# Recurrent attention on eight cores: gates divided by the denominator on GpSimd, products kept in PSUM, two output tiles in turns

### Which function is being tuned?

```python
x = x + 0.5 * ffn(layernorm(x))
x = x + attn(layernorm(x))
x = x + 0.5 * ffn(layernorm(x))

# ffn: xr, xk are mixes of a token and the one before it
r = sigmoid(xr @ Wr.T); k = xk @ Wk.T
ffn = r * (square(relu(k)) @ Wv.T)

# attn: k, v, r from three mixes; per head (16 heads of 64) a scan over the tokens
eu = exp(u + k)
num = sa + eu * v
den = sb + max(sum(eu), 1e-6)
sa = ew * sa + exp(k) * v
sb = ew * sb + sum(exp(k))
attn = (sigmoid(r) * num / den) @ Wo.T
```

### Which lines change?

GpSimd adds 1 to tanh(R) and multiplies it by the reciprocal of the denominator, which now lies in SBUF in the buffer `ztm`. ScalarE writes tanh(R) to SBUF, into the X buffer of this phase's K mix, instead of back to PSUM. VectorE writes exp(K)·V, then the numerator, in place of V in PSUM, and g is one multiplication of that by the gate. V and R chunks are filled with R running ahead by two chunks. The eight mixes for the next phase's K, made before between the scans, come after them; four of the next phase's second mixes come within its K stage. The denominator is finished before the first product with V. The first two output tiles are computed together, six rows of g each and then the last two. In the prologue SyncE issues the three constants ahead of x, GpSimd issues weights in another order, and ScalarE norms a tile while the one before is transposed. The statistics of x in phase 0 move from the last four to the first four chunks.

```diff
+def vr_fill():
+    order = ["r0", "r1"]
+    for j in range(8):
+        order.append(f"v{j}")
+        if j < 6:
+            order.append(f"r{j + 2}")
+    return order
+VR = vr_fill()
...
+    def slot_no(p, m):
+        return (mix_no(p) + m + attn_no(p)) % 3
     def xslot(p, m):
-        return X[(mix_no(p) + m) % 3][:].rearrange("p (cc t) -> p cc t", cc=8)
+        return X[slot_no(p, m)][:].rearrange("p (cc t) -> p cc t", cc=8)
+    def gate(p, j):
+        o = BLK * (j % 4)
+        return X[slot_no(p, 0)][:].bitcast(F32)[:, o:o + BLK]
+    rden = ztm[0][:].bitcast(F32)
+    def vbank(p, j):
+        return bank(fill_no(p) + 8 + VR.index(f"v{j}"))
+    def rbank(p, j):
+        return bank(fill_no(p) + 8 + VR.index(f"r{j}"))
...
+            def o_pair(f, t, cc):
+                a = gj(cc)[:, 128 * t:128 * (t + 1)]
+                t_.matmul(bank(f), a, w3["wot"][:, cc, 0:512],
+                          start=cc == 0, stop=cc == 7)
+                return t_.matmul(bank(f + 1), a, w3["wot"][:, cc, 512:1024],
+                                 start=cc == 0, stop=cc == 7)
             k_stage(p, "wkt")
-            for j in range(8):
-                chunk(p, 1, "wvt", j, f0 + 2 * j).then_inc(sAv, 1)
-                if j == 0:
+            for i, name in enumerate(VR):
+                j = int(name[1])
+                if name[0] == "v":
+                    chunk(p, 1, "wvt", j, f0 + i).then_inc(sAv, 1)
+                else:
+                    chunk(p, 2, "wrt", j, f0 + i).then_inc(sAr, 1)
+                if i == 0:
                     t_.wait_ge(vE, 7 * (ai + 1))
                     if ai > 0:
-                        t_.wait_ge(vNr, 8 * ai)
+                        t_.wait_ge(vDs, 4 * ai)
                     t_.matmul(D[:], two[:], S[:, 0:BLK], start=True,
                               stop=True).then_inc(sDm, 1)
-                chunk(p, 2, "wrt", j, f0 + 2 * j + 1).then_inc(sAr, 1)
-            for t in range(4):
-                c = slice(128 * t, 128 * (t + 1))
-                token_tile(p, t, f0 + 16 + 2 * t, lambda cc: gj(cc)[:, c],
-                           "wot",
-                           (vG, 8 * ai) if t == 0 else None).then_inc(sO, 1)
+            for ccs in (range(0, 6), range(6, 8)):
+                for t in range(2):
+                    f = f0 + 16 + 2 * t
+                    if ccs[0] == 0:
+                        bank_free(f)
+                        bank_free(f + 1)
+                    for cc in ccs:
+                        weight_ready(p, "wot", cc)
+                        t_.wait_ge(vG, 8 * ai + cc + 1)
+                        last = o_pair(f, t, cc)
+                    if ccs[-1] == 7:
+                        last.then_inc(sO, 1)
+            for t in range(2, 4):
+                f = f0 + 16 + 2 * t
+                bank_free(f)
+                bank_free(f + 1)
+                for cc in range(8):
+                    last = o_pair(f, t, cc)
+                last.then_inc(sO, 1)
...
+                if late_mixes(p) and j < 4:
+                    mix(p, 1, 4 + j)
...
                 mix(p, 2, j)
-            def gate(j):
-                v.wait_ge(vNr, 8 * ai + j + 1)
-                v.wait_ge(aTa, 8 * ai + j + 1)
-                v.scalar_tensor_tensor(gj(j), bank(f0 + 2 * j + 1), 1.0, ek(j),
-                                       ALU.add, ALU.mult).then_inc(vG, 1)
+                if late_mixes(p) and j < 4:
+                    mix(p, 1, 4 + j)
+            cb = scar[s][:, 8:9]
+            v.wait_ge(sDm, ai + 1)
+            v.tensor_copy(S[:, 0:1], cb)
+            v.tensor_tensor_scan(sy, ewb, D[:], cb, ALU.mult,
+                                 ALU.add).then_inc(vDs, 1)
+            v.tensor_scalar(rden, D[:], eu, 2e-6, ALU.mult,
+                            ALU.max).then_inc(vDs, 1)
+            v.wait_ge(vDs, 4 * ai + 2)
+            v.tensor_copy(cb, S[:, BLK:BLK + 1])
+            v.tensor_add(rden, rden, sx).then_inc(vDs, 1)
+            v.wait_ge(vDs, 4 * ai + 3)
+            v.reciprocal(rden, rden).then_inc(vDs, 1)
+            def gated(j):
+                v.wait_ge(gQ, 8 * ai + j + 1)
+                v.wait_ge(vNu, 8 * ai + j + 1)
+                v.tensor_mul(gj(j), vbank(p, j), gate(p, j)).then_inc(vG, 1)
+            def ekv(j):
+                v.wait_ge(sAv, 8 * ai + j + 1)
+                v.tensor_mul(vbank(p, j), ek(j), vbank(p, j)).then_inc(vEv, 1)
+            ekv(0)
             for j in range(8):
-                v.wait_ge(sAv, 8 * ai + j + 1)
-                if j == 0:
-                    v.wait_ge(vE, 7 * ai + 7)
-                v.tensor_mul(ek(j), ek(j), bank(f0 + 2 * j)).then_inc(vEv, 1)
-                if j == 0:
-                    cb = scar[s][:, 8:9]
-                    v.wait_ge(sDm, ai + 1)
-                    v.tensor_copy(S[:, 0:1], cb)
-                    v.tensor_tensor_scan(sy, ewb, D[:], cb, ALU.mult,
-                                         ALU.add).then_inc(vDs, 1)
-                    mix(q, 0, j)
-                    v.wait_ge(vDs, 4 * ai + 1)
-                    v.tensor_scalar(D[:], D[:], eu, 2e-6, ALU.mult,
-                                    ALU.max).then_inc(vDs, 1)
-                    v.tensor_copy(cb, S[:, BLK:BLK + 1])
-                    v.wait_ge(vDs, 4 * ai + 2)
-                    v.tensor_add(D[:], D[:], sx).then_inc(vDs, 1)
-                    v.wait_ge(vDs, 4 * ai + 3)
-                    v.reciprocal(D[:], D[:]).then_inc(vDs, 1)
-                    v.wait_ge(vDs, 4 * ai + 4)
-                else:
-                    mix(q, 0, j)
+                n = vbank(p, j)
+                if j > 0:
                     v.wait_ge(vNu, 8 * ai + j)
                 cj = scar[s][:, j:j + 1]
                 v.tensor_copy(S[:, 0:1], cj)
+                if j > 0:
+                    gated(j - 1)
                 v.wait_ge(vEv, 8 * ai + j + 1)
-                v.tensor_tensor_scan(sy, ewb, ek(j), cj, ALU.mult,
+                v.tensor_tensor_scan(sy, ewb, n, cj, ALU.mult,
                                      ALU.add).then_inc(vSc, 1)
-                if j > 0:
-                    gate(j - 1)
+                if j < 7:
+                    ekv(j + 1)
                 v.wait_ge(vSc, 8 * ai + j + 1)
                 v.tensor_copy(cj, S[:, BLK:BLK + 1])
-                v.scalar_tensor_tensor(ek(j), ek(j), eu, sx, ALU.mult,
+                v.scalar_tensor_tensor(n, n, eu, sx, ALU.mult,
                                        ALU.add).then_inc(vNu, 1)
-                v.wait_ge(vNu, 8 * ai + j + 1)
-                v.tensor_mul(ek(j), ek(j), D[:]).then_inc(vNr, 1)
-            gate(7)
+            gated(7)
+            mix(q, 0, 0)
+            mix(q, 0, 1)
             for t in range(4):
-                mix(q, 1, 2 * t)
                 v.wait_ge(sO, 4 * ai + t + 1)
                 v.tensor_add(rtile(p, t), rtile(p, t),
                              banks(f0 + 16 + 2 * t)).then_inc(vR, 1)
-                mix(q, 1, 2 * t + 1)
-                stats(nx, t)
+                if t < 3:
+                    mix(q, 0, 2 * t + 2)
+                    mix(q, 0, 2 * t + 3)
+                if t > 0:
+                    stats(nx, t - 1)
+            stats(nx, 3)
+            for cc in range(4):
+                mix(q, 1, cc)
...
-        s_.dma_start(sml[:], sml_d).then_inc(sC, 16)
-        s_.dma_start(idb[:], idf_d).then_inc(sC, 16)
-        s_.dma_start(two[:], two_d).then_inc(sC, 16)
...
             for j in range(8):
-                mu_z(q, 0, j)
                 s_.wait_ge(sAr, 8 * ai + j + 1)
-                r = bank(f0 + 9 + 2 * j)
-                s_.activation(r, r, AF.Tanh, scale=0.5).then_inc(aTa, 1)
+                if j >= 4:
+                    s_.wait_ge(vG, 8 * ai + j - 3)
+                s_.activation(gate(p, j), rbank(p, j), AF.Tanh,
+                              scale=0.5).then_inc(aTa, 1)
             for cc in range(8):
+                mu_z(q, 0, cc)
+            for cc in range(4):
                 mu_z(q, 1, cc)
             norm(nx, 0)
             norm(nx, 1)
-        for t in range(4):
-            norm(0, t)
-            evict_z(0, t)
+            for cc in range(4, 8):
+                mu_z(q, 1, cc)
+        norm(0, 0)
+        norm(0, 1)
+        evict_z(0, 0)
+        norm(0, 2)
+        evict_z(0, 1)
+        norm(0, 3)
+        evict_z(0, 2)
+        evict_z(0, 3)
...
-        g.wait_ge(sLoad[0][1], 16)
...
+        g.wait_ge(sLoad[0][0], 16)
+        weight("fwkt", 0, 8)
+        g.wait_ge(sC, 16 * 3)
+        for t in range(4):
+            rstd(0, t)
+        weight("fwrt", 0, 8)
+        weight("fwvt", 0, 8)
+        for t in range(4):
+            rstd(1, t)
+        for nm in WNAMES[3:]:
+            weight(nm, 0, 8)
+        for p in range(NPH):
+            if is_attn(p):
+                ai = attn_no(p)
+                for j in range(8):
+                    g.wait_ge(aTa, 8 * ai + j + 1)
```

(79 more changed lines are left out.)

### What did one profiled run look like?

The page is one execution under the profiler, slowest core; times in us unless marked ns, Lnnn a source line. Parts: engine busy times, 40 slices in busy tenths (PEclk is TensorE's granted clock), DMA queues, the critical chain, the costliest instruction groups (busy, mean ns, idle before and its releaser), DMA issues.

```text
span 1352.7 us, 19264 instructions; the slowest of 8 cores (1343.0 to 1352.7 us)
## 1 busy us (share of the span) xinstructions
PE 1209.8 (89%) x5904; PEld 551.6 (41%) x5904; DVE 1007.5 (74%) x1579; ACT 695.5 (51%) x1012; POOL 143.2 (11%) x348
## 2 busy tenths in 40 slices
PE   1899878799999988889999997988999998796998
PEld 1344334244444433334444442433444444342443
DVE  2667898966666799895667689897666678989653
ACT  4756536365576634437655763524666565363531
POOL 5520000011010101000110100101001100010100
PEclk9999999899999998989999998998999999898999
DMA  7993000003200000001230000000212000000011
GB/s 142 195 166 61 1 1 1 1 1 125 94 32 0 2 1 1 0 1 47 79 126 1 1 1 1 1 0 1 94 71 87 0 1 1 1 1 1 1 63 63
DMA packets 17811, 49.59 MB, mean 37 GB/s; under 512 B 2224, under 2 KB 2352, under 8 KB 17712
## 3 DMA queue, kind: packets, MB, share of 16 engines
q0 software_dynamic: 8064, 14.68, 7.2%
q1 hardware_dynamic: 9216, 33.56, 7.1%
q10 hardware_dynamic: 432, 0.12, 0.0%
HBM read 46.26 MB, written 16.78 MB: 47 GB/s over the span
## 4 chain that ended last, share of the span: by engine, by line
PE 61%; DVE 19%; issue 9%; ACT 5%; DMA 3%; POOL 2%; DVEq 1%; ACTq 0%; POOLq 0%
PE G L277 20%; PE G L279 20%; PE G L262 19%; DVE S L453 6%; DVE E L459 3%; DVE E L429 3%; PE Tp L244 3%; DMA fwvt_s<-fwvt 3%; DVE D L445 2%; ACT ztm L503 2%; ACT X L533 1%; ACT E L557 1%; DVE E L422 1%; DMA two_s<-two 1%; DVE small L458 1%
## 5 line engine op out<-in xcount | busy, mean ns | idle before, releaser
L367 DVE SCALAR_TENSOR_TENSOR X<-zfm,small,X 128x512 bf16<-128x512 bf16 x448 | 323.7, 745 | 49.1 <-ACT X L533 48.7
L533 ACT ACTIVATE X<-zfm,sml_s 128x512 bf16<-128x512 bf16 x448 | 293.1, 711 | 0.0
L262 PE MATMUL G<-X,fwkt_s 128*128 128x512 bf16 x1024 | 234.5, 382 | 3.6 <-DVE X L367 3.0
L503 ACT ACTIVATE ztm<-R,small 128x1024 bf16<-128x1024 f32 x96 | 118.7, 1237 | 161.1 <-POOL small L645 161.1
L277 PE MATMUL G<-fwvt_s,E 128*128 128x512 bf16 x512 | 195.1, 381 | 1.0 <-DMA fwvt_s<-fwvt 1.0
L279 PE MATMUL G<-fwvt_s,E 128*128 128x512 bf16 x512 | 194.9, 381 | 0.0
L279 PE MATMUL G<-fwrt_s,X 128*128 128x512 bf16 x512 | 194.1, 379 | 0.0
L277 PE MATMUL G<-fwrt_s,X 128*128 128x512 bf16 x512 | 194.0, 379 | 0.0
L262 PE MATMUL G<-X,wrt_s 128*128 128x512 bf16 x512 | 131.4, 403 | 48.4 <-DVE E L422 48.4
L386 DVE SCALAR_TENSOR_TENSOR E<-E,G 128x1024 f32<-128x1024 f32 x64 | 78.1, 1220 | 101.6 <-PE G L279 101.4
L262 PEld LDWEIGHTS G<-X,fwkt_s 128*128 128x128 bf16 x1024 | 98.8, 98 | 118.1 <-issue 9.0
(11 more groups left out here) (55 smaller groups left out, 1267.1 us busy)
## 6 DMA issues: line engine op xcount, KB each, us to landing
R<-x SPq DMA_DIRECT2D x32, 512.0 KB, 3.6
out<-R SPq DMA_DIRECT2D x32, 512.0 KB, 2.7
fwkt_s<-fwkt POOLq DMA_DIRECT2D x8, 256.0 KB, 5.6
fwrt_s<-fwrt POOLq DMA_DIRECT2D x8, 256.0 KB, 20.6
fwvt_s<-fwvt POOLq DMA_DIRECT2D x8, 256.0 KB, 30.4
wkt_s<-wkt POOLq DMA_DIRECT2D x8, 256.0 KB, 15.9
wvt_s<-wvt POOLq DMA_DIRECT2D x8, 256.0 KB, 24.6
wrt_s<-wrt POOLq DMA_DIRECT2D x8, 256.0 KB, 33.3
```

The lines of the kernel that those rows point to most:

```text
L262: last = t_.matmul(bank(f), w3[name][:, j, 128 * cc:128 * (cc + 1)], x[:, cc, :], start=cc == 0, stop=cc == 7)
L367: v.scalar_tensor_tensor(x, z3[seq_of(p)][:, cc, 0:BLK], omu_ap(p, m, cc), x, ALU.mult, ALU.add).then_inc(vX, 1)
L503: s_.activation(ztm[n % 2][:], rtile(p, t), AF.Identity, bias=rn[n % 4][:, 1:2], scale=rn[n % 4][:, 0:1]).then_inc(aN, 1)
L533: s_.activation(xslot(p, m)[:, cc, :], z3[seq_of(p)][:, cc, 1:BLK + 1], AF.Identity, scale=mu_ap(p, m, cc)).then_inc(aM, 1)
```

### How long did it take before?

| what | value |
|---|---|
| runs | 1356.55, 1356.36, 1354.86 us |
| profiled execution | 1354.22 us; span of its slowest core 1352.7 us |
| TensorE matmul busy | 1209.8 us, 89% |
| VectorE busy | 1007.5 us, 74% |
| ScalarE busy | 695.5 us, 51% |
| GpSimd busy | 143.2 us, 11% |
| granted clock of that core | 0.971 of full speed |
| constants landed | 11.25 us; first K matmul 31.01 us |
| first attention phase: first matmul on the last g, then first K matmul of the next phase | 192.94 us, 203.89 us |
| second attention phase: the same two | 267.03 us, 279.67 us |

### What was expected?

VectorE was taken as the limit in the scan part of attention phases. Four pairs of phases (4.5 and 10.5 us) give 60 us, the prologue 3: 1356 - 63 = 1293 us; expected 1295, between 1272 and 1322 us.

### Faster or slower?

The edit saved 4.8% of the run time.

The kernel after takes 1291.35 us (median of four runs) where the kernel before takes 1356.45 us: 0.952 of the time, 95% interval 0.9498 to 0.9542. One disturbed run on either side, 1434.35 and 1440.76 us, is left out of the ratio; the other three of the kernel after lie between 1289.86 and 1291.46 us. The profiled execution's span is 1289.9 us against 1352.7 us, 62.8 us less.

The account below looks back on a forecast made before the run.

Parts of the forecast that it names:

- The round: VectorE's scans in an attention phase: without the reciprocal product (0.61 us) and a mix (0.73 us), 4.61 us becomes about 3.4.
- the last g would come 9 us earlier: End of an attention phase's scans: eight rounds each save 1.2 us, about 9.5 us per phase.
- the open term: GpSimd's price for its two operations at 512 elements, shown by no row; both must fit within a 3.4 us round.
- The way to slower: GpSimd takes 5 us for both operations: 13 us more per phase, 104 us in eight, about 1397 us; slower had chance 0.08.
- nearly one output tile less: Behind the last g of an attention phase: nearly one output tile less of work stays there; no separate time given.
- the K stage would become longer: Between two attention phases: VectorE nearly full, second norm waiting, four more ScalarE products before the exponentials; 4.5 us net remains.
- 4.5 us were counted between two attentions: Attention phase followed by another attention: net saving of 4.5 us from about 9.5 us, as its K stage becomes longer.
- 10.5 us ahead of an ffn: Attention phase followed by an ffn: saving of 10.5 us, as VectorE has slack there.
- The prologue: Start of the kernel: earlier constants and less serial ScalarE work may give 3 us, part given back by ffn weights' DMA.

### Why was the prediction right?

**The main cause.** The time fell from 1356.45 to 1291.35 us above all because the product with the reciprocal of the denominator left VectorE, whose loop of scans held up TensorE, and went to GpSimd. With that product alone put back on VectorE (the 1 + tanh folded into its gate product, GpSimd without gates), and all else as changed, the kernel took 1334.68 us, 43.3 of the 65.1 us. Its round of scans rose from 3.46 to 4.06 us. Counted from the first V or R matmul of an attention phase to the first V or R (or ffn R) matmul of the next phase, the eight attention phases of a core took 595.1 us before, 537.8 us after and 581.9 us with the product put back (medians of the eight cores): within the change as it stands, the product is worth 44.1 us, against the 57.2 us by which the change shortened the same phases. On the slowest cores it is 48.2 of 60.7 us. Eight rounds of 0.60 us in eight phases make 38 us of it.

**The round.** The prediction took 0.61 us for the product and 0.73 us for a mix with a short copy off a round of 4.61 us and said about 3.4 us; it was 3.46 us. It said the last g would come 9 us earlier; in the first attention phase it started at 180.97 instead of 192.10 us, 11.1 us earlier, of which 2.1 us are the prologue's. But only the product's share is shown to be a gain. Moving the mixes shortened the round and moved their work behind it: with the mixes back between the scans (and the gates in E, and ScalarE's products in the earlier order) the kernel took 1284.75 us, less than the 1291.35 us with the mixes outside. Their place in the round cost 0.35 us, not the 0.66 us that they take by themselves, since they fill waits of VectorE on its own results; behind the last g their absence let the next phase's statistics come earlier, and the output tiles and K stages took 4.8 us less per phase, against 4.2 us more in the V and R stage.

**GpSimd.** This was the open term: both operations had to fit in 3.4 us. They take 1.49 and 1.27 us, a gate every 2.87 us, and VectorE never waited for one: each of the 64 gates was ready 2.08 to 5.67 us before its use. The way to slower, 5 us for a gate, did not come.

**The work behind the last g.** The prediction counted nearly one output tile less there. With the tiles one after the other again the kernel took 1306.55 us; its eight phases lasted 16.7 us longer, 2.1 us each. The size is right, the way goes through VectorE: it waited 2.35 us for the second tile, ahead of the additions and statistics on which the next norms depend. TensorE's matmuls there started every 0.43 us, at a granted clock of 0.50 of full speed (1.2 of 2.4 GHz), after it had waited 2.87 and 1.90 us for the last two g; later ones came every 0.21 us at 1.00.

**What was given back.** The prediction said that the K stage would become longer, because VectorE's statistics come late for the second norm and four more products of ScalarE stand behind that norm. Both show. The eight K stages grew from 131.3 to 164.8 us in all, 33.5 us, on the slowest cores. Before, the second norm started 0.8 to 1.3 us ahead of the first K matmul and the first exponential 2.0 us behind it; after, the norm started 3.4 to 5.1 us and the exponential 7.0 to 8.7 us behind it. In the first such stage TensorE then waited 3.26 us for the transposes' bank, and its next 16 matmuls took 4.66 instead of 3.62 us. The granted clock, 1.00 over every K stage before, was 0.92 over six of the eight after. With the four products moved into ScalarE's wait ahead of the norms the kernel took 1270.98 us, 20.4 us less than the change, 18.7 us of it in the eight phases; the K stages fell to 142.3 us, at a clock of 1.00. With the mixes back between the scans, the products left in place and the norm only 1.25 us behind the first K matmul (1.60 us once), they fell to 138.3 us, at 1.00 as well. So either remedy takes back most of the loss; no run has both.

**The two kinds of phase.** 4.5 us were counted between two attentions and 10.5 us ahead of an ffn. They were 6.5 us (75.0 to 68.5) and 8.7 us (74.6 to 66.0), so four pairs give 60.7 us where 60 were said: two errors that cancel, so the closeness of the sum is luck (over the medians of the cores it is 57.2 us). Between two attentions the last g came 9.0 us earlier, from there to the next K stage 2.3 us went, and the K stage took back 4.8 us; the prediction took 5 us or more off its 9.5. Ahead of an ffn the first two gains were 9.2 and 3.0 us, and the K stage took back 3.6 us, where the prediction saw slack and took back nothing: that stage took 17.9 and 18.1 us in two phases and 21.3 us in the first and the last, instead of the 16.1 us of before. In the first, TensorE waited 2.86 us for a transpose's bank to be emptied, and its granted clock was 0.92 of full speed over that stage, where it was 1.00 in the phase with 17.9 us.

**The prologue.** 3 us were counted. On the slowest cores 2.1 us were left at the first V or R matmul (146.7 to 144.6 us), by the medians of the cores 3.8 us (146.3 to 142.5). On the slowest core the first K matmul came 3.7 us earlier; the first ffn phase then took back part of it, from its first ffn R matmul to the next phase's K 37.8 us instead of 36.8 us.

**What stays open.** The parts put back one by one do not add up to the change. By the medians of the cores 44.1 us for the product and 16.0 for the tiles, less 5.3 for the mixes, happen to give 54.9 of the 57.2 us, but the late products of ScalarE, 18.6 us, are in the change too, as a loss. So the parts that no run separates (R running ahead of V, the denominator first, the four later mixes, products in PSUM) or the interplay of all of them must hold about 20 us of gain. The parts also overlap: taking back the move of the mixes and moving the products ahead shorten the same K stages, so their numbers cannot simply be added.

### What carries over to other kernels?

Where one engine is full in a loop, price the instruction that another engine can take, from its start to its successor's start, and check that the other engine's pace stays below the shortened loop: here 2.87 against 3.46 us. Work that is only moved out of such a loop may cost more outside, since inside it can fill waits on the loop's own results: here 0.35 us of the round for a mix of 0.66 us. When a stage is shortened, look at what now stands between its end and the next stage's first instruction on every engine: four small products in the wrong place cost 18.7 us beside a gain of 65.1 us, and the mixes that were moved out of the loop delayed the statistics on which the same stage waited.

### What did the runs show of the hardware?

GpSimd's one-input operation was the slower one: adding a constant to 128x512 f32 took 1490 ns, multiplying two such tiles 1268 ns, where VectorE's product of the gate took 691 ns. The Trainium skill's page "GPSIMD Engine Reference", section 4.1, calls one-input operations roughly line-rate and two-input ones about 2 times slower than VectorE's. The trace agrees on the second (1268 against 691 ns, 1.8 times) and not on the first.

GpSimd's gates did not slow VectorE: within the kernel after, the 48 scans that run under GpSimd's work took 1273 ns on average and the 8 clear of it 1272 ns, the products of exp(K) with V 674 ns in 40 cases under it and in 8 clear of it (before, 1278 and 682 ns). The Trainium skill's page "Trainium Architecture — The Big Picture", section "What this means for kernel authors", says that the port which the two engines share is locked by one of them at a time. In these f32 operations, both with an operand in PSUM, the trace shows no cost of it.
